# Linear attention: centring folded into the query weights, its turned input taken from a transposed quantised product

**Profile.** How to read it: one execution, slowest core, us unless ns; L and a number is a source line. 1 busy time by engine, 2 the same in 40 slices (tenths; PEclk the granted TensorE clock), 3 DMA queues, 4 the chain that set the end, 5 groups by cost and what they waited for, 6 DMA issues and landing times.

```text
span 119.8 us, 2795 instructions; the slowest of 8 cores (118.6 to 119.8 us)
## 1 busy us (share of the span) xinstructions
PE 109.4 (91%) x1049; PEld 96.2 (80%) x1049; DVE 71.2 (59%) x254; ACT 62.9 (53%) x184; POOL 27.1 (23%) x54
## 2 busy tenths in 40 slices
PE   6979997999999999996999989979889898999992
PEld 6958885999987799784799957667879686999991
DVE  1358377534658788565389984977763865322151
ACT  4024813575438899892177276742800652575640
POOL 5139926283003000200860006201001012000000
PEclk9999999999999999999999999999999999999999
DMA  1789999999999999820000000000000000000000
GB/s 41 122 225 190 257 247 306 323 369 314 257 335 327 319 316 327 354 96 0 0 0 5 3 0 3 5 0 0 0 0 5 0 0 0 0 5 3 0 0 25
DMA packets 4048, 14.31 MB, mean 119 GB/s; under 512 B 577, under 2 KB 1730, under 8 KB 3394
## 3 DMA queue, kind: packets, MB, share of 16 engines
q1 hardware_dynamic: 4034, 14.13, 38.5%
HBM read 14.06 MB, written 0.07 MB: 118 GB/s over the span
## 4 chain that ended last, share of the span: by engine, by line
PE 63%; DVE 17%; ACT 7%; issue 4%; DMA 4%; POOL 1%; SPq 1%; POOLq 0%; DVEq 0%
PE bank L1545 16%; PE bank L1564 12%; PE bank L1332 5%; ACT hs L558 5%; PE bank L1457 5%; PE bank L1471 4%; DMA params<-params_in 4%; PE bank L1295 2%; DVE rinv L876 2%; DVE negmb L867 2%; PE bank L1319 1%; ACT early L624 1%; PE bank L1439 1%; PE bank L1250 1%; POOL rs L401 1%
## 5 line engine op out<-in xcount | busy, mean ns | idle before, releaser
L1545 PE MATMUL bank<-xnT,moe 128*128 128x128 f32 x160 | 21.8, 278 | 0.3 <-DVE xnT L786 0.3
L1457 PE MATMUL bank<-ones 128*128 128x128 f32 x132 | 19.8, 296 | 1.1 <-POOL ones L403 1.1
L1545 PEld LDWEIGHTS bank<-xnT,moe 128*128 128x128 f32 x160 | 19.5, 192 | 0.7 <-DVE xnT L786 0.7
L1457 PEld LDWEIGHTS bank<-ones 128*128 128x128 f32 x132 | 18.4, 213 | 1.1 <-POOL ones L403 1.1
L659 ACT ACTIVATE hs<-bank,moe 128x128 f32<-128x128 f32 x48 | 13.9, 368 | 8.3 <-PE bank L1545 8.3
L1564 PE MATMUL bank<-moe,hs 128*128 128x128 f32 x120 | 16.6, 278 | 0.0
L1564 PEld LDWEIGHTS bank<-moe,hs 128*128 128x128 f32 x120 | 14.8, 192 | 0.4
L397 POOL TENSOR_TENSOR rstd<-veps,neghalf 128x1 f32<-128x1 f32 x7 | 3.9, 557 | 38.4 <-DVE veps L772 32.6
L1019 DVE SCALAR_TENSOR_TENSOR acc<-bank,wgt,acc 128x128 f32<-128x128 f32 x16 | 5.6, 349 | 10.2 <-PE bank L1564 10.1
L512 ACT ACTIVATE early<-bank 128x384 f32<-128x384 f32 (+2 forms) x10 | 4.8, 480 | 5.2 <-PE bank L1713 1.7
L1471 PE MATMUL bank<-early 128*128 128x128 f32 x48 | 6.6, 281 | 0.0
(11 more groups left out here) (328 smaller groups left out, 217.9 us busy)
## 6 DMA issues: line engine op xcount, KB each, us to landing
moe<-moe_in SPq DMA_DIRECT2D x4, 1028.0 KB, 16.6
moe<-moe_in SPq DMA_DIRECT2D x4, 768.0 KB, 18.4
moe<-moe_in SPq DMA_DIRECT2D x4, 514.0 KB, 12.4
params<-params_in SPq DMA_DIRECT2D x1, 1100.0 KB, 11.6
params<-params_in SPq DMA_DIRECT2D x1, 802.0 KB, 8.4
params<-params_in SPq DMA_DIRECT2D x1, 768.0 KB, 10.4
params<-params_in SPq DMA_DIRECT2D x1, 455.0 KB, 5.5
early<-gens_in SPq DMA_DIRECT2D x1, 384.0 KB, 5.1
```

Of the source, the lines that this page charges most:

```text
L1457: mm(bank[ps][:, 0:128], ones[:], ones[:], start=True, stop=True)
L1545: last = mm(dst, expert(m, e)[:, cols], xnT[:, n], start=True, stop=True)
```

**Timings so far.**

| What | before |
| --- | --- |
| median of 3 runs | 121.45 us (121.33 to 121.52) |
| span of the profiled execution, its slowest core | 119.8 us (cores: 118.6 to 119.8) |
| mean granted TensorE clock, by core | 0.998 to 1.000 |
| busy TensorE / VectorE / ScalarE / GpSimd | 109.4 / 71.2 / 62.9 / 27.1 us |
| chain that ended last: PE / DVE / ACT | 63% / 17% / 7% of the span |

**Reference program.**

```python
def _layernorm(x, eps=1e-05):
    return (x - mean(x)) / sqrt(var(x) + eps)

def _bitlinear(x, w):                       # w is (out, in)
    return einsum('bsi,oi->bso', _act_quant(x), _weight_quant(w))   # 8-bit rows, ternary weights

def _L2_ffn_ref(x, w_gate, w_up, w_down):   # 128 -> 512 -> 128
    gate = silu(_bitlinear(x, w_gate))
    up = _bitlinear(x, w_up)
    return _bitlinear(gate * up, w_down)

def _L3_xattn_ref(x, context, Wq, Wkv, null_kv, ln_q_g, ln_q_b, ln_out_g, ln_out_b, Wout):
    q = x @ Wq                              # 128 -> 8 heads x 64
    q = layer_norm(q, ln_q_g, ln_q_b)
    q = softmax(q, axis=-1) * 8.0           # by head
    ...                                     # k, v from the context alone
    out = layer_norm(q @ (k^T v), ln_out_g, ln_out_b)
    return out @ Wout

...
x = x + _L2_ffn_ref(_layernorm(x), ...)
x = x + _L3_xattn_ref(_layernorm(x), ctx_1024, ...)
x = x + _L3_ffn_ref(_layernorm(x), ...)     # eight experts, two per token
```

**Patch.** The query weights are centred along their input dimension as well, with the matrix `centring` (identity minus 1/128), so the query products can take `x` with its mean in it. The turned input is no longer a transpose of the new, centred `x`: TensorE sums in one PSUM group the transposed old `x`, divided by the scale of the quantised product, and the quantised down product with its operands exchanged, which gives it in the layout features x tokens. The result is `x` times a factor per token, which the normalisation of `q` divides out; the epsilon term is scaled to match (`hsc[:, 6:7]`), and its part with the variance of `x` is added to the Gram matrix by a product of `centring` and `guard`. The counts of three `keep_clock` calls fall from 7, 6 and 4 to 1, 1 and 3, and one call of 2 goes.

```diff
# set-up and weights
+        centring, guard = sb("centring", [D, D]), sb("guard", [D, D])
+        x_unscaled = sb("x_unscaled", [T, D])
...
# GpSimd, in its program before deviation(2)
+            nc.gpsimd.tensor_scalar(centring[:], ident, 1.0 / D, None, ALU.subtract).then_inc(centring_made, 1)
+            pool.wait_ge(centring_made, 1)
+            nc.gpsimd.tensor_scalar(guard[:], centring[:], EPS * INNER / D, None, ALU.mult).then_inc(centring_made, 1)
...
# GpSimd, between deviation(5) and deviation3(0)
+            pool.wait_ge(scale_ready, 1)
+            pool.wait_ge(x_ready, 5)
+            nc.gpsimd.tensor_scalar(x_unscaled[:], x[:], hsc[:, 2:3], wsc[:, 1, 2:3], ALU.mult, ALU.mult).then_inc(x_unscaled_ready, 1)
...
# ScalarE, bit_ffn
                 copy(wq_turned, bank[6][:]).then_inc(turned_weights, 1)
+                act.wait_ge(final_weights, 1)
+                copy(wq_final, bank[3][:]).then_inc(final_weights, 1)
...
# VectorE, layer_norm
-                if n == 6:
-
-                    nc.vector.tensor_scalar(xn[:, n], x[:], mv[:, n, 0:1], None, ALU.subtract).then_inc(xn_ready, 1)
-                    link(nc.vector.tensor_scalar(ve3[:, 2:3], mv[:, n, 1:2], EPS, EPS, ALU.add, ALU.mult))
-                    return
...
# VectorE, bit_ffn
                 nc.vector.tensor_scalar(hsc[:, 4:5], hsc[:, 1:2], wsc[:, 0, 2:3], None, ALU.mult)
+                unscale = signal(nc.vector.tensor_scalar(hsc[:, 5:6], hsc[:, 2:3], wsc[:, 1, 2:3], None, ALU.mult))
...
+                dve.wait_ge(dchain, unscale)
+                link(nc.vector.tensor_scalar(hsc[:, 6:7], hsc[:, 5:6], hsc[:, 5:6], EPS ** 2, ALU.mult, ALU.mult))
                 dve.wait_ge(dn_ps, 1)
...
# VectorE, linear_attention
-                layer_norm(6)
...
-                link(nc.vector.scalar_tensor_tensor(xr[:], xn[:, 6], 1.0, bank[2][:, 0:D], ALU.mult, ALU.mult,
+                link(nc.vector.scalar_tensor_tensor(xr[:], x[:], 1.0, bank[2][:, 0:D], ALU.mult, ALU.mult,
                                                     accum_out=mv3[:, 0, 1:2]))
-                nc.vector.tensor_scalar(ve3[:, 0:1], mv3[:, 0, 1:2], ve3[:, 2:3], None, ALU.add).then_inc(ve3_ready, 1)
+                nc.vector.tensor_scalar(ve3[:, 0:1], mv3[:, 0, 1:2], hsc[:, 5:6], hsc[:, 6:7], ALU.mult, ALU.add).then_inc(ve3_ready, 1)
...
# TensorE, bit_ffn
-                    last = mm(bank[6][:, 0:128], block, block, start=j == 0, stop=j == BLOCKS - 1)
-                last.then_inc(gram_ps, 1)
+                    mm(bank[6][:, 0:128], block, block, start=j == 0, stop=False)
+                mm(bank[6][:, 0:128], centring[:], guard[:], start=False, stop=True).then_inc(gram_ps, 1)
                 keep_clock(7)
...
                 pe.wait_ge(wq_ready, 3)
+                pe.wait_ge(x_unscaled_ready, 1)
+                mm(bank[4][:, xnT_at], x_unscaled[:], ident, start=True, stop=False)
                 for j in range(4):
                     pe.wait_ge(hqT_ready, j // 2 + 1)
+                    last = mm(bank[4][:, xnT_at], wq[:, 2, 128 * j:128 * j + 128], hqT[:, 128 * j:128 * j + 128], start=False,
+                              stop=j == 3)
+                last.then_inc(xnT_ps, 1)
+                for j in range(4):
                     last = mm(bank[3][:, 0:128], hqT[:, 128 * j:128 * j + 128], wq[:, 2, 128 * j:128 * j + 128], start=j == 0,
                               stop=j == 3)
                 last.then_inc(dn_ps, 1)
...
# TensorE, linear_attention
-                turn_norm(6)
-                keep_clock(2)
                 pe.wait_ge(params_loaded[5], 16)
                 pe.wait_ge(gram_ready, 1)
-                pe.wait_ge(gained_weights, 1)
+                pe.wait_ge(final_weights, 2)
...
-                    mm(bank[i][:, c], xnT[:, 6], wq_gained[:, c], start=True, stop=True).then_inc(q3_ps, 1)
+                    mm(bank[i][:, c], xnT[:, 6], wq_final[:, c], start=True, stop=True).then_inc(q3_ps, 1)
...
-                keep_clock(4)
+                keep_clock(3)
...
# TensorE, the main program
             pe.wait_ge(centred_weights, 2)
+            pe.wait_ge(centring_made, 2)
             for j in range(BLOCKS):
-                last = nc.tensor.transpose(bank[6][:, 128 * j:128 * (j + 1)], wq_centred[:, 128 * j:128 * (j + 1)], ident)
+                last = mm(bank[6][:, 128 * j:128 * (j + 1)], wq_centred[:, 128 * j:128 * (j + 1)], centring[:], start=True, stop=True)
             last.then_inc(turned_weights, 1)
-            keep_clock(7)
+            pe.wait_ge(gained_weights, 1)
+            mm(bank[3][:], centring[:], wq_gained, start=True, stop=True).then_inc(final_weights, 1)
+            keep_clock(1)
             bit_ffn()
-            keep_clock(6)
+            keep_clock(1)
             linear_attention()
             keep_clock(7)
             experts(2)
```

More of the change, by code:

```diff
@@ L209, in build @@
         asc = sb("asc", [T, 6])
-        hsc = sb("hsc", [T, 6])
+        hsc = sb("hsc", [T, 8])
         xr = sb("xr", [T, D])
@@ L226, in build @@
         wq_centred, wq_gained, wq_turned = late[:, 7 * INNER:8 * INNER], late[:, 8 * INNER:9 * INNER], late[:, 6 * INNER:7 * INNER]
+        wq_final = late[:, 7 * INNER:8 * INNER]
+        centring, guard = sb("centring", [D, D]), sb("guard", [D, D])
+        x_unscaled = sb("x_unscaled", [T, D])
         wq_mean = sb("wq_mean", [D, 1])
@@ L290, in build @@
             "centred_weights", "gained_weights", "turned_weights", "gram_ps", "gram_ready")]
+        centring_made, final_weights, x_unscaled_ready = [sem(n) for n in ("centring_made", "final_weights", "x_unscaled_ready")]
         lno_ps, lno_ready, q3_ps, qs_ready, qe_ready, qeT_ps, qeT_ready, o3_ps, o3_ready, o3T_ps, o3T_ready, y3_ps = [sem(n) for n in (
@@ L1248, in turn_norm @@
             def turn_norm(n):
-                pe.wait_ge(xn_ready, n + 1)
+                pe.wait_ge(xn_ready, n + 1 if n < 6 else n)
                 nc.tensor.transpose(bank[4][:, xnT_at], xn[:, n], ident).then_inc(xnT_ps, 1)
```

**Estimate beforehand.** The prediction took a chain of short dependent steps, not any engine's throughput, to bound the kernel where the change acts. A gain of 1.64 us less 0.1 for small delays gave 121.45 - 1.55 = 119.9 us, range 119.5 to 120.6.

**After the run.** The edit saved 1.2% of the run time.

| What | before | after |
| --- | --- | --- |
| median | 121.39 us (121.20 to 121.52, 4 runs) | 119.94 us (119.80 to 120.15, 4 runs) |
| ratio of the times | | 0.9879 (95% interval 0.9865 to 0.9893) |
| span, slowest core | 119.8 us | 118.1 us |
| mean granted TensorE clock, by core | 0.998 to 1.000 | 0.997 to 1.000 |
| busy TensorE / VectorE / ScalarE / GpSimd | 109.4 / 71.2 / 62.9 / 27.1 us | 107.8 / 70.6 / 63.5 / 28.9 us |

The kernel is 1.2% faster, 1.45 us by the medians. Some executions run slower, with a lower granted clock on more cores; the ratios leave them out and the medians do not, so a ratio can differ a little from the quotient of two medians.

What follows compares the result with a forecast made beforehand.

Steps and rivals of the forecast that it cites:

- The copy starts where the x update used to start: Between down product and Gram product: ScalarE's copy follows the quantised product directly, starting near 88.27 instead of 89.91 us.
- The gain in the chain: From the end of the down product to the copy: 1.64 us saved, which should reach the kernel's end.
- The x update moves behind the exchanged product: Second down product goes behind the first: about 0.2 us of TensorE, x update ends near 88.85, ahead of 89.30.
- The unscaling on GpSimd is ready in time: After the reciprocal at 86.20: about 0.82 us, ends near 87.1; its transposing product, about 0.3 us, done before 87.9.
- 0.1 us is lost to small delays: Taken off the 1.64 us gain of the chain: 0.1 us for small delays, leaving 1.55 us.
- leave TensorE idle for 0.5 us: Weight product of about 1.0 us and a 0.25 us filler replace 1.73 us of fillers; 0.5 us idle, nothing late.
- Fewer fillers lower the clock: Strongest way to a slower kernel: clock falls in this stage, time 123.2 us; slower by over 0.2% given 0.04.
- the 3.3 us put on it: Price of the lower clock: about 3.3 us of TensorE work in the chain between 82.4 and 101 would double.

**Why the prediction was right.**

The cause of the 1.45 us is a shorter chain of dependent steps from the quantised down product to the Gram product: from the reciprocal of the activation scales to VectorE's read of the Gram product the kernel before takes 4.90 us and the kernel after 3.24 us. It comes in two parts that were run apart. Without the statistics and the subtraction, but with the transpose still taken from the updated x, the distance was 4.02 us and the kernel 0.78% faster (ratio 0.9922, 0.9908 to 0.9936). The exchanged product, which lets ScalarE copy the turned input without waiting for the update of x and a transpose, brings the rest: 0.78 us of the distance, and the ratio of 0.9879. Of these 0.78 us, 0.15 us are lost again behind the read, and the two ratios differ by 0.43%, about 0.52 us. The granted clock stayed at 0.997 or more on every core.

- The copy starts where the x update used to start: predicted 88.27 us in the old kernel's time, measured 2.22 us after the reciprocal, which is 88.26. The read of the Gram product was predicted at 89.30 and came at 89.28 on the same scale. The gain in the chain was put at 1.64 us and measured 1.66 us.
- The x update moves behind the exchanged product, but still ends before the read: predicted end 88.85, measured 88.89 on that scale, 0.39 us ahead of the read. With the statistics put back as dead work this slack covered part of their 0.87 us: the read came 0.51 us later and the kernel was still 0.88% faster than before (ratio 0.9912, 0.9898 to 0.9926).
- The unscaling on GpSimd is ready in time: the price taken from another GpSimd operation of this shape was 0.82 us, it took 0.60 us, and its product was issued at 86.80, ahead of the first quantised product at 87.24. The price was too high by 0.22 us, on the safe side.
- 0.1 us is lost to small delays: 0.09 us were, behind the read, mostly in an instruction with two scalars from memory (0.27 against 0.21 us).
- The new 128x512 weight product and one filler, in place of seven fillers, leave TensorE idle for 0.5 us: a step that missed. TensorE was busy 1.98 of the 2.00 us from 80 to 82. The sum left out a term: the turn of the weights is now four products with `centring` and takes 1.06 us, where the four transposes took 0.60 us. The filler took 0.38 us and not 0.25 us. So from the start of this turn to the end of the filler it is 2.14 us, against 2.17 us before to the end of the seven fillers, and the next operand was there just then, at 81.98. It cost nothing here, and it took away one of the two idle stretches that the next step is about.
- Fewer fillers lower the clock, given little since the idle stretches are short and the clock was 1.000 before: the outcome was as said, the reason was not good enough, and in that the forecast was lucky. The kernel before with nothing but the filler cuts of the change lost the clock on six of eight cores and took 0.81% longer (ratio 1.0081, 1.0063 to 1.0099). TensorE idled there for 1.36 us and for 1.04 us, stretches that I would have called short. With only the fillers ahead of the quantised block cut, two cores lost the clock; with only those around the turn cut, six did. The kernel after kept its clock with the same cuts, and in it TensorE was busy all of 88 to 90 us (2.00 us, against 0.58 us in the kernel with the cuts alone), because the shorter chain had closed that stretch, and the longer turn and the new weight product had filled the other. That these are why it kept its clock is read from the comparison; no run took them out one by one. The clock of 1.000 before was held by the fillers, and was no evidence that they could go. The price was too high as well: the 3.3 us put on it took every product of the stage at the lower level, while the fall lasted about 3 us and cost 1.30 us from the read to the last update, on the cores where it came late in the stage.

The filler cuts are part of the change in another sense: they brought none of the gain (a core of the kernel with the cuts alone that kept its clock took 13.39 us from the reciprocal to the last update, against 13.40 us), but with the old counts of 7, 6 and 4 in the new kernel the gain was gone. It took 122.01 us, 0.40% longer than before, as the fillers then ran while the operands of the products behind them were ready: 1.07 us in the quantised block and 0.92 us ahead of the Gram product.

**What to carry to other kernels.**

Follow a value through its layouts: where a product is scaled, added, normalised and then transposed only to be multiplied again, the transposed product can be formed beside the plain one, and what is linear (centring) can move into the weights, or what the next normalisation divides out (the scale of a token) can be left in. Price it by the distance between two instructions that both kernels have, and give the other branch of the chain its own deadline, as it has just become the next limit. Products of ones are sized to one wait: when the wait shrinks they must shrink with it, and when they are cut while the wait stays, the clock may go; so change the two together.

**What the runs showed of the hardware.**

- Granted clock: in the kernel before, with fillers removed, TensorE idled 1.36 us ahead of the quantised block and 1.04 us ahead of the turn of x, and the granted clock went from 1.00 to 0.50 (2.4 to 1.2 GHz) for about 3 us on six of eight cores, on four of them at 90 to 94 us and on two at 82 to 85 us. Two cores of the same execution, with the same program, did not fall, and no run here shows what decides between the cores. With only the first of the two stretches idle, two cores fell at 82 to 86 us; with only the second, six fell behind it. The mechanism is that of the Trainium skill, page "TensorE: Matmul & The Clock Gate", section "What's actually happening": a gate halves the array's clock by how busy it has been of late. The trace agrees with that much: the stretch ahead of the fall on core 2 has TensorE busy 0.58 of 2.00 us.
- At the lower level the same eight products of 128x128 took 1.92 us in place of 1.05 us. About 3 us at the lower level cost 1.30 us from the Gram read to the last update (9.80 against 8.50 us); the delay was all there when ScalarE's exponential behind these products started (4.47 against 3.17 us after the read).
- A float32 GpSimd operation of 128x128 with two scalars per partition took 0.60 us for the unscaling and 0.82 us for an earlier subtraction and product of the same shape in the kernel before; the two differ in the operation, and no run here says more.
